# Local scores by quarters of the array, fillers in the first steps only, two weight loads on ScalarE's queue, and another order

## The chip, the cores and the metric

The kernel runs on all 8 cores of one Trainium2 chip. Each core works alone on one half of one of four sequences; nothing is exchanged. The time is the device time in microseconds of the slowest core, lower is better. Engine names: PE is TensorE, DVE is VectorE, ACT is ScalarE, POOL is GpSimd, SP is SyncE, which issues most DMAs.

## What is computed

```python
x = L0_attn_x                      # (4, 512, 128) fp32
xn = _layernorm(x, axis=-1)
x = x + attn(xn) + ffn(xn)
# attn ("main"): 8 heads of 16, causal over all keys, plus a rank-one bias per head; softmax; @ Wout
# ffn ("window"): 2 layers, each:
h = shift_token(x); q, k, v = split(h @ wqkv)      # 8 heads of 64
q = l2norm(q) * qs; k = l2norm(k) * ksc            # then rotary with a decay scale
o = local_attention(q, k, v)                       # windows of 64, each sees itself and the one before
x = x + o @ wo
h = layernorm(shift_token(x)) @ w1 + b1; a, g = split(h)
x = x + (a * gelu(g)) @ w2 + b2
```

## The kernel before, in words

A core holds 512 rows of x in four tiles of 128 and owns 320 rows of the output. The work is cut into small named steps. A table, ORDER, lists them all in one line of sequence, and every engine walks this list from start to end and issues the part of each step that is its own. So ORDER sets the order on each engine, and semaphores (`wait_ge`, `then_inc`) tie the engines together; a step with a star has one of its parts on the other of two engines (for `add`, `norm`, `ropeT`, `v`, `wT` the star means DVE; for `weights` it means POOL). An engine never overtakes: an instruction that waits holds up all that stand behind it.

The window part runs over six numbers n: tiles n = 0, 1, 2 are layer 0, tiles 3, 4, 5 are layer 1. For n = 0 and n = 3 only the upper window of the tile is wanted (one half), and n = 3 is "packed" (its 64 rows of q and of k stand side by side). Tiles 1, 2, 4, 5 are whole, with two halves w = 0, 1. The steps of one tile are:

- `qkv n w`: PE projects q (w = 0), k (w = 1) and v (w = 2). The banks of q and k come from a pool of two, so `qkv 1 0` needs the bank that `rot 0 0` (DVE) has read. ACT squares q and k.
- `rot n w` (L1079, L1084) on DVE multiplies with the rotary tables; `add` (L597), `sums` (L1049) and `newton` (L1058 to L1066) with `log` on ACT give the norm; `norm` (L609) applies it.
- `ropeT n w` (L1290): PE transposes q or k. ACT copies q out of PSUM twice (L879, L880), each copy one half of the partitions, into `bdq`: a 128x128 block per pair of heads that holds head A in one quarter, head B in the opposite one, and zeros in the rest. The zeros were written once by POOL (`clear`, L761).
- `score n w`: one matmul puts the mask into a bank (L1306), then for each of the 4 pairs of heads one fp32 matmul of 128x128 blocks of `bdq` and kT adds the scores (L1315). DVE takes the row maxima (L1106), ACT the exponentials (L901), `weights` divides (reciprocal L1115, product L667).
- `wT`, `pv`, `wo`: transposes (L1325), weights by values (matmuls of 64 columns in the two column halves of the array), and the projection; then `centre`, `var`, `rstd`, `mlp`, `w2` for the second half of the layer.

The main part runs beside it: `geo` (DVE, L1013 to L1024) makes the key weights from Wm, `mqkv` projects, `split` and `get` make bf16 stacks, `mmax` (18 units, DVE reduces L1170) finds the row maxima, `mmaxT` moves them, `mexp` and `mpv` are the exponentials and the weighted values, `mden` the denominators: ACT takes a logarithm and an exponential (L945, L947), DVE one Newton step (L1190, L1193), and `mscale` on POOL multiplies (L801).

`warm i n` issues n fillers: matmuls of zeros with 512 columns into a bank that nobody has begun to use. Before, there are 32: 4 at the start, 12 ahead of the second part of x, and 5, 4, 2 and 5 later.

`stat`, `xn`, `xT`, `xcopy` bring in x, in two parts: part 0 is tile 1 (DMA into xid), part 1 is tiles 2, 3 and 0 (DMA into xtok). DVE takes statistics and normalises, POOL takes the power -0.5, PE transposes, and ACT and DVE copy into xs (shifted) and xT (plain).

In the profile one fp32 matmul is two MATMUL records, one bf16 matmul is one. L1215 is the helper through which nearly all matmuls go.

## Time and profile before

| | |
|---|---|
| time, median of 3 runs | 104.49 us (104.32 to 104.55) |
| the profiled execution | 104.86 us, span of its slowest core 103.1 us |
| span of the cores | 100.9 to 103.1 us |
| PE busy | 94.9 us, 92% of the span |
| DVE busy | 75.5 us, 73% |
| ACT busy | 62.4 us, 61% |
| POOL busy | 46.6 us, 45% |
| chain that ended last | PE 43% of the span, DVE and waits under 1% |

The chain is followed back from the last instruction and here reaches only to 55.88 us. A row of a timeline gives start, length, engine, line and operation, tiles and shapes, and in brackets the idle time just before it with what ended it. Records of one kind that follow each other are merged; a PE record's length includes about 0.17 us in which the next one already runs, so spacings are taken from starts.

### The profile page before, as it was taken

To read this page: it belongs to the slowest core of one execution; us is meant where nothing else is said; L and a number is where in the kernel's file an instruction comes from. 1 tells how busy PE (TensorE), PEld (TensorE's weight loads), DVE (VectorE), ACT (ScalarE), POOL (GpSimd) and SP (SyncE) were. 2 spreads that over 40 slices of the span, in tenths; PEclk is the share of its full clock that TensorE was granted. 3 is DMA by queue.
4 is the path that set the end of the run, shared out by engine and by line. 5 is a ranking of instruction groups with operands and counts; after the bars stand their busy time and mean duration, and the time that the engine had idled before them with its cause. 6 is when DMAs were issued, how large, how long until landed. Compare 5 with 4: busy or idle time off the path is not lost. (4 is left out here: it accounts for less than half of the span.)

```text
span 103.1 us, 2401 instructions; the slowest of 8 cores (100.9 to 103.1 us)
## 1 busy us (share of the span) xinstructions
PE 94.9 (92%) x775; PEld 68.3 (66%) x775; DVE 75.5 (73%) x198; ACT 62.4 (61%) x187; POOL 46.6 (45%) x58
## 2 busy tenths in 40 slices
PE   6139999999999999899999999999999999999990
PEld 1022354564769688687984686369798789968990
DVE  0270959999996995996999989989978653744621
ACT  3112025686998837564432698989999986329410
...
GB/s 62 123 272 301 301 337 311 303 143 153 121 172 83 51 0 6 0 0 0 0 6 0 17 45 0 102 0 10 0 0 3 40 18 6 0 0 0 0 0 64
DMA packets 5490, 7.85 MB, mean 76 GB/s; under 512 B 850, under 2 KB 4066, under 8 KB 5474
## 3 DMA queue, kind: packets, MB, share of 16 engines
...
q8 instruction: 6, 0.10, 0.4%
...
## 5 line engine op out<-in xcount | busy, mean ns | idle before, releaser
L1215 PE MATMUL ps<-Wf,xs 128*128 128x512 f32 (+1 forms) x36 | 18.1, 633 | 1.2 <-DMA Wf<-in_wqkv 1.2
L901 ACT ACTIVATE pw<-ps,wmx 128x128 f32<-128x128 f32 (+1 forms) x40 | 13.9, 368 | 3.9 <-DVE wmx L1106 3.8
L609 POOL TENSOR_TENSOR qk<-qk,rn 128x512 f32<-128x512 f32 x10 | 10.7, 1079 | 7.3 <-DVE rn L1066 7.3
L597 POOL TENSOR_TENSOR qk<-qk,rs 128x512 f32<-128x512 f32 x7 | 9.4, 1337 | 9.2 <-DVE rs L1084 5.2
L667 POOL TENSOR_TENSOR pw<-pw,wrec 128x512 f32<-128x512 f32 (+1 forms) x7 | 6.8, 979 | 13.6 <-DVE wrec L1115 13.6
L1215 PE MATMUL ps<-cb 128*128 128x128 bf16 (+3 forms) x58 | 12.3, 241 | 0.0
L1215 PE MATMUL acc<-spin 128*128 128x512 bf16 x32 | 10.8, 487 | 1.0 <-DVE spin L955 1.0
L1170 DVE TENSOR_REDUCE mmx<-ps 128x1 f32<-128x512 f32 (+2 forms) x18 | 10.6, 624 | 1.0 <-PE ps L1215 0.9
L886 ACT ACTIVATE sq<-ps 128x512 f32<-128x512 f32 x11 | 6.5, 596 | 7.8 <-PE ps L1215 4.7
L1215 PEld LDWEIGHTS ps<-kT,bdq 128*128 128x128 f32 x80 | 10.2, 191 | 1.3 <-issue 1.0
L1215 PE MATMUL ps<-kT,bdq 128*128 128x128 f32 (+1 forms) x80 | 10.6, 275 | 0.0
L938 ACT ACTIVATE pm<-ps 128x320 f32<-128x320 f32 (+2 forms) x18 | 8.4, 511 | 0.6 <-PE ps L1215 0.6
L901 ACT ACTIVATION_READ_ACCUMULATOR pw<-ps,wmx 128x1 f32 x40 | 8.5, 212 | 0.0
L1215 PEld LDWEIGHTS ps<-Wf,xs 128*128 128x128 f32 (+1 forms) x36 | 5.8, 190 | 4.0 <-issue 1.9
L1215 PEld LDWEIGHTS acc<-spin 128*128 128x128 bf16 x32 | 3.8, 120 | 6.8 <-issue 4.7
L1079 DVE TENSOR_TENSOR qk<-ps,rt 128x512 f32<-128x512 f32 x11 | 7.5, 683 | 0.4 <-PE ps L1290 0.3
L1106 DVE TENSOR_REDUCE wmx<-ps 128x4 f32<-128x512 f32 (+1 forms) x10 | 6.6, 660 | 1.6 <-PE ps L1215 1.3
L1215 PE MATMUL ps<-hc,lay 128*128 128x192 f32 (+3 forms) x48 | 7.6, 304 | 0.0
L1084 DVE TENSOR_TENSOR rs<-ps,rt 128x512 f32<-128x512 f32 x11 | 7.5, 678 | 0.0
L1049 DVE TENSOR_REDUCE ss<-sq 128x8 f32<-128x512 f32 x11 | 7.0, 675 | 0.0
L1290 PE MATMUL ps<-xid,qk 128*128 128x128 f32 x44 | 6.6, 277 | 0.3 <-POOL qk L609 0.2
L1215 PEld LDWEIGHTS ps<-hc,lay 128*128 128x128 f32 (+1 forms) x48 | 6.5, 179 | 0.4 <-issue 0.3
...
## 6 DMA issues: line engine op xcount, KB each, us to landing
...
xtok<-in_x SPq DMA_DIRECT2D x1, 192.0 KB, 2.7
```

The source lines that it names most:

```text
L597: eng.tensor_tensor(qk[:, b, hs, :], qk[:, b, hs, :], rs[:, b, hs, :], ALU.add).then_inc(s_sum[w], 1)
L609: eng.tensor_tensor(qk[:, b, hs, :], qk[:, b, hs, :], rn[:, b, hs].rearrange("p (h a) -> p h a", a=1).to_broadcast([P, FH, FD]), ALU.mult) ...
L667: eng.tensor_tensor(pw[:, b, w, :, ks], pw[:, b, w, :, ks], wrec[:, b, NP * w:NP * w + NP].rearrange("p (c a) -> p c a", a=1).to_broadcast ...
L901: act.activation(pw[:, b, w, c, keys_of(n)], src[:, c, :], ACT.Exp, bias=wmx[:, b, k:k + 1], accum_out=wsum[:, b, k:k + 1])\
L938: act.activation(pm[:, k % NPM, 0:wd], bank(st, 0)[:, 0:wd], ACT.Exp).then_inc(s_pm, 1)
L1049: dve.tensor_reduce(ss[:, b, hs], sq[:, b, hs, :], AX.X, ALU.add).then_inc(s_ss, 1 + packed(n))
L1079: dve.tensor_tensor(qk[:, b, hs, :], src.rearrange("p (h d) -> p h d", h=FH), rt[:, l, 2 * w, i:i + 1, :].to_broadcast([P, FH, FD]), ALU.m ...
L1084: dve.tensor_tensor(rs[:, b, hs, :].rearrange("p h (a d) -> p h a d", a=2), src.rearrange("p (h a d) -> p h a d", h=FH, a=2)[:, :, ::-1, : ...
L1106: dve.tensor_reduce(wmx[:, b, NP * w:NP * w + NP], src, AX.X, ALU.max, negate=True)\
L1170: dve.tensor_reduce(mmx[:, hs[0]:hs[-1] + 1, I - TILE0], src, AX.X, ALU.max, negate=True)\
L1215: return pe.matmul(o, a, b, start=start, stop=stop)
L1290: i = pe.transpose(o[:, P * c:P * c + P], qk[:, n % 2, h:h + 2, :].rearrange("p h d -> p (h d)"), identf)
```

## The change

Four things change.

1. Loads: the two DMAs of q and k weights (`Wf`, 256 KB each) leave SP's queue, where they stood third and fourth, and are issued by ACT as its first instructions.
2. Start and order: the statistics of both parts of x come first; the second part's `xT` comes right behind `qkv 0 0`; its plain copy is on ACT (`xcopy 1*`); `geo` stands behind it. Fillers are 11 in a row at the start, and none later (the remaining `warm` steps have a count of 0). Later steps are permuted a little, and stars change: `v 2` from ACT to DVE, `weights 2 0` from POOL to DVE, and `add 2 0` and `add 2 1` exchange DVE and POOL; in layer 1 `weights 3 1` and `weights 5 0` from POOL to DVE, `norm 5 1` from DVE to POOL, `norm 4 1` and `add 5 0` from POOL to DVE, `v 5` and `ropeT 4 1` from DVE to ACT, `wT 4 0` and `wT 5 1` from ACT to DVE, `wT 4 1` from DVE to ACT. `rows` (DVE, L1201) comes earlier.
3. Scores: `bdq` with its zeros becomes `qT` without, filled by one copy of 128 partitions. Each head's product is a matmul of its own on a quarter of the array (64 rows, 64 columns). Whole tiles do both halves in one step: two masks into two banks, then 16 matmuls, where even pairs go to one bank and odd pairs to the other with their heads crossed over.
4. `mden 1` takes one DVE reciprocal of 128x320 instead of the logarithm, exponential and Newton step. `mden 0` stays.

```diff
-stat 0, clear, get 0 0, warm 1 4, xn 0, xT 0, qkv 0 0, get 1 0, xcopy 0, tables 0 0, stat 1, geo, warm 0 12,
+stat 0, warm 0 5, warm 1 6, stat 1, warm 2 0, xn 0, xT 0, warm 3 0, xn 1, qkv 0 0, xcopy 0, get 0 0, xT 1,
+xcopy 1*, warm 4 0, geo, rot 0 0, rot 0 1, tables 0 0, qkv 0 1, tables 0 1, warm 5 0, add 0 0, sums 0,
...
-        bdq = sb("bdq", [P, 2, NP, 2, 2, WIN])
+        qT = sb("qT", [P, 2, NP, 2, WIN])
...
+        def place(n, w, c):
+            return (c & 1, 2 * w + c // 2) if len(windows_of(n)) == 2 else (1, c)
+        def crossed(n, c):
+            return c & 1 if len(windows_of(n)) == 2 else 0
...
         def _(sp):
-            for w in range(2):
-                sp.dma_start(Wf[:, 0, INNER * w:INNER * (w + 1)], wqkv[0, :, INNER * w:INNER * (w + 1)])\
-                    .then_inc(s_wf[w], 16)
...
-                elif kind == "clear":
-                    pool.memset(bdq[:, :, :, :, :, :], 0.0).then_inc(s_bq0, 1)
...
         def _(act):
+            for w in range(2):
+                act.dma_start(Wf[:, 0, INNER * w:INNER * (w + 1)], wqkv[0, :, INNER * w:INNER * (w + 1)])\
+                    .then_inc(s_wf[w], 16)
             act.wait_ge(s_pset, N_PSET)
...
+                elif kind == "xcopy" and starred(st):
+                    act.wait_ge(s_xhi, st[1] + 1)
+                    whole_x(copy, st[1])
...
-                    act.activation(bdq[0:64, n % 2, :, :, 0, :], src[0:64], ACT.Copy).then_inc(s_bdq, 1)
-                    act.activation(bdq[64:P, n % 2, :, :, 1, :], src[64:P], ACT.Copy).then_inc(s_bdq, 1)
+                    act.activation(qT[:, n % 2, :, :, :], src, ACT.Copy).then_inc(s_bdq, 1)
...
+                    if g:
+                        dve.reciprocal(mrec[:, :], sums).then_inc(s_mrec, 1)
+                        continue
...
-                    for c in range(NP):
-                        i = mm(o[:, P * c:P * c + P].rearrange("p (b j) -> p b j", b=2),
-                               bdq[:, n % 2, c, w, :, :].rearrange("p a i -> p (a i)"),
-                               kT[:, c, i0:i0 + other + 1:other, :], False, c == NP - 1)
+                    for w in windows_of(n):
+                        other = NTW if w else NTW - 1
+                        for c in range(NP):
+                            s, e = place(n, w, c)
+                            for a in range(2):
+                                dims, to = slice(FD * a, FD * a + FD), FD * (a ^ crossed(n, c))
+                                q = qT[dims, n % 2, c, w, :]
+                                last = w == 1 and e == NP - 1
...
+                                    i = mm(bank(("score", n, s), 0)[to:to + FD, P * e:P * e + P]
+                                           .rearrange("p (b j) -> p b j", b=2), q,
+                                           kT[dims, c, i0:i0 + other + 1:other, :], False, last)
```

What the table does to the engines is seen best in their instructions. PE from its start, before (spin is the filler's operand, xn the normalised x, Wf the window weights, Wm the main weights):

```order
L1215 MATMUL acc<-spin 128x512 x4
L1232 MATMUL ps<-xid,xn 128x128
L1215 MATMUL ps<-Wf,xs 128x512
L1215 MATMUL acc<-spin 128x512 x12
L1232 MATMUL ps<-xid,xn 128x128 x3
L1215 MATMUL ps<-Wf,xs 128x512 x2
L1215 MATMUL ps<-xT,Wm 128x384
L1215 MATMUL acc<-spin 128x512 x5
```

And now:

```order
L1225 MATMUL acc<-spin 128x512 x11
L1242 MATMUL ps<-xid,xn 128x128
L1225 MATMUL ps<-Wf,xs 128x512
L1242 MATMUL ps<-xid,xn 128x128 x3
L1225 MATMUL ps<-Wf,xs 128x512 x2
L1225 MATMUL ps<-xT,Wm 128x384
L1225 MATMUL ps<-Wf,xs 128x512 x3
```

The twelve fillers between the two transposes of x are gone from that place, and so are the five before tile 1's projections.

DVE at the same place, from the statistics of part 1 to the second `rot`, before (bst: statistics, wdot to Wk2: `geo`, qk and rs: `rot`):

```order
L975 BN_STATS bst<-xtok 128x6 x3
L979 BN_AGGR bag<-bst 128x2 x3
L981 TENSOR_SCALAR vpe<-bag 128x3
L1013 TENSOR_TENSOR wdot<-Wm,sm 128x24
...
L1024 TENSOR_TENSOR Wk<-Wk,wgd 128x8x3
L986 TENSOR_SCALAR xn<-xtok,bag,rsx 128x128 x3
L1079 TENSOR_TENSOR qk<-ps,rt 128x512
L1084 TENSOR_TENSOR rs<-ps,rt 128x512
L1005 COPY xT<-ps 128x256
L1005 COPY xT<-ps 128x128
L994 COPY xs<-ps 64x256
L1079 TENSOR_TENSOR qk<-ps,rt 128x512
```

And now:

```order
L993 TENSOR_SCALAR vpe<-bag 128x3
L998 TENSOR_SCALAR xn<-xid,bag,rsx 128x128
L1006 COPY xs<-ps 64x128
L1009 COPY xa<-ps 64x1
L998 TENSOR_SCALAR xn<-xtok,bag,rsx 128x128 x3
L627 COPY xT<-ps 128x128
L1006 COPY xs<-ps 64x256
L1019 TENSOR_TENSOR wdot<-Wm,sm 128x24
...
L1030 TENSOR_TENSOR Wk<-Wk,wgd 128x8x3
L1085 TENSOR_TENSOR qk<-ps,rt 128x512
L1090 TENSOR_TENSOR rs<-ps,rt 128x512
L1085 TENSOR_TENSOR qk<-ps,rt 128x512
```

Both parts of x are done ahead of `geo`, and nothing stands between the two `rot` steps of tile 0.

## Rows read from the trace of the kernel before

**Rows 1.** The cores: span and mean granted TensorE clock.
```profile
core 0: 101.8 us, clock 1.000
core 4: 103.1 us, clock 1.000
```
**Rows 2.** The chain that ended last, core 4: start, length, what.
```profile
58.15 8.18 PE ps L1215 x54
92.77 7.93 PE ps L1215 x66
```
**Rows 3.** Five stages: their length, each engine's busy time and records, clock, DMA.
```profile
0.00:14.10 14.10, 9.21 (x23) 3.36 (x24) 5.93 (x28) 2.15 (x3) 5.95 (x16) 1.00 0.81 223
14.10:34.00 19.90, 19.54 (x103) 12.49 (x102) 17.95 (x45) 14.94 (x43) 13.80 (x15) 1.00 0.82 189
38.20:57.90 19.70, 19.18 (x186) 14.72 (x185) 16.84 (x41) 9.85 (x30) 7.54 (x11) 1.00 0.01 2
57.90:84.00 26.10, 26.10 (x241) 19.59 (x239) 22.71 (x56) 24.30 (x83) 14.63 (x13) 1.00 0.10 23
```
**Rows 4.** PE, timeline of the first 18 us.
```profile
7.23 2.07 PE L1215 MATMUL ps<-Wf,xs 128*128 128x512 f32 x2 [1.22 <-DMA Wf<-in_wqkv]
9.09 4.83 PE L1215 MATMUL acc<-spin 128*128 128x512 bf16 x12
13.76 0.49 PE L1232 MATMUL ps<-xid,xn 128*128 128x128 f32 x3
14.08 1.88 PE L1215 MATMUL ps<-Wf,xs 128*128 128x512 f32 x4
16.45 1.25 PE L1215 MATMUL acc<-spin 128*128 128x512 bf16 x5
```
**Rows 5.** DVE, timeline from the first statistics to the last `weights` of layer 0.
```profile
3.63 0.29 DVE L975 BATCH_NORM_STATS2 bst<-xid 128x6 f32<-128x128 f32 x1 [2.48 <-DMA xid<-in_x_first]
10.37 0.18 DVE L1013 TENSOR_TENSOR wdot<-Wm,sm 128x24 f32<-128x24 f32 x1 [2.50 <-DMA Wm<-in_Wqkv]
11.45 0.85 DVE L986 TENSOR_SCALAR xn<-xtok,bag,rsx 128x128 f32<-128x128 f32 x3
12.22 0.68 DVE L1079 TENSOR_TENSOR qk<-ps,rt 128x512 f32<-128x512 f32 x1
12.82 0.68 DVE L1084 TENSOR_TENSOR rs<-ps,rt 128x512 f32<-128x512 f32 x1
17.05 1.27 DVE L1049 TENSOR_REDUCE ss<-sq 128x8 f32<-128x512 f32 x2
32.05 0.35 DVE L1035 TENSOR_TENSOR sm<-sm,ps 128x2 f32<-128x2 f32 x4 [0.66 <-PE ps L1215]
40.80 0.18 DVE L1115 RECIPROCAL wrec<-wsum 128x4 f32<-128x4 f32 x1 [1.03 <-ACT pw L901]
43.46 0.17 DVE L1115 RECIPROCAL wrec<-wsum 128x4 f32<-128x4 f32 x1
```
**Rows 6.** PE, timeline: a half tile's scores, the first two groups of a `pv`, a packed projection.
```profile
75.51 1.05 PE L1215 MATMUL ps<-kT,bdq 128*128 128x128 f32 x8
38.58 0.34 PE L1215 MATMUL ps<-pT,ve 128*64 128x64 f32 x4
38.75 0.29 PE L1215 MATMUL ps<-pT,va 128*64 128x64 f32 x4
54.68 1.08 PE L1215 MATMUL ps<-Wf,xs 128*64 128x512 f32 x4
```
**Rows 7.** ACT, groups by line and form: the two copies of q.
```profile
L880 ACT ACTIVATE bdq<-ps 64x512 f32<-64x512 f32 x5 | 3.0, 593 | 0.1
```
**Rows 8.** DVE, groups by line and form: the small reciprocals, half of the Newton step.
```profile
L1115 DVE RECIPROCAL wrec<-wsum 128x4 f32<-128x4 f32 x10 | 1.7, 173 | 2.0 <-ACT pw L901 1.8
L1190 DVE SCALAR_TENSOR_TENSOR ps<-ps,mr 128x320 f32<-128x320 f32 x2 | 1.0, 500 | 3.1 <-ACT mr L947 3.1
```
**Rows 9.** DMA issues: KB each, median us to landing.
```profile
Wm<-in_Wqkv SPq DMA_DIRECT2D x1, 192.0 KB, 6.8
```

More of the change, by code:

```diff
@@ L175 @@
-mexp 0 8, ropeT 3 0, mpv 0 1, mpv 0 2, mpv 0 3, mexp 1 0, rot 5 1, mexp 1 1, mcopy 0, newton 5, mexp 1 2,
-norm 5 0, mexp 1 3, ropeT 4 0, ropeT 4 1*, mexp 1 4, exp 3 1, score 3 1, add 5 1*, mpv 1 0, mexp 1 5,
-ropeT 5 0, norm 5 1*, weights 3 1*, score 4 0, ropeT 5 1*, score 4 1, weights 4 0*, score 5 0, wT 3 1*,
-score 5 1, exp 4 0, exp 4 1, weights 4 1*, v 5*, weights 5 0*, exp 5 0, weights 5 1, qkv 5 2, exp 5 1, wT 4 0,
-pv 3, mpv 1 1, mexp 1 6, wT 4 1*, fold 1, wT 5 0*, mexp 1 7, wT 5 1, mden 0, pv 4, pv 5, wo 1 0, wo 1 1,
@@ new lines @@
+log 0, warm 8 0, newton 1, qkv 1 0, v 1, norm 0 1, qkv 1 1, qkv 1 2, split 0, add 1 0, log 1, ropeT 0 0,
+rot 2 0, add 1 1*, norm 1 0, warm 9 0, qkv 2 0, mqkv 1, ropeT 0 1, qkv 2 1, get 0 1, mqkv 2, rot 2 1, norm 1 1,
+add 2 0, ropeT 1 0, split 1, score 0 1, sums 2, ropeT 1 1, add 2 1*, exp 0 1, log 2, newton 2, qkv 2 2,
+exp 1 0, get 0 2, warm 10 0, weights 0 1*, warm 11 0, get 1 1, get 1 2, score 1 0, score 1 1, exp 1 1, bias 0,
+v 2*, warm 12 0, wT 0 1*, weights 1 0, ropeT 2 0, pv 0, weights 1 1, norm 2 0, ropeT 2 1*, exp 2 0, wT 1 0*,
@@ new lines @@
+norm 2 1, wT 1 1*, score 2 0, score 2 1, pv 1, weights 2 0, exp 2 1, mmax 0 0, mmax 0 1, weights 2 1*, wo 0 0,
+mmax 0 2, wT 2 0, mmax 0 3, centre 0 0, mmax 0 4, wT 2 1, mmax 0 5, mmax 0 6, var 0 0, mmax 0 7, pv 2,
+mmax 0 8, rstd 0 0, mmax 1 0, wo 0 1, mmax 1 1, mmax 1 2, mlp 0 0 0, fold 0, mmax 1 3, warm 13 0, mlp 0 0 1,
+mlp 0 0 2, centre 0 1, tables 1 0, mmax 1 4, mmax 1 5, w2 0 0, var 0 1, mmax 1 6, mmax 1 7, mmax 1 8, qkv 3 0,
+tables 1 1, rstd 0 1, qkv 3 2, v 3, warm 14 0, qkv 4 0, mmaxT, sums 3, rot 3 0, mlp 0 1 0, mlp 0 1 1, add 3 0,
@@ new lines @@
+ropeT 5 1*, norm 5 0, weights 3 1, rows, norm 5 1, weights 4 0*, score 5 0, mpv 1 0, weights 4 1*, score 5 1,
+exp 5 0, wT 3 1*, weights 5 0, mscale 0, fold 1, qkv 5 2, wT 4 0*, weights 5 1, mpv 1 1, exp 5 1, v 5, wT 4 1,
+pv 3, mexp 1 6, wT 5 0*, wT 5 1*, mden 0, pv 4, pv 5, wo 1 0, mexp 1 7, wo 1 1, centre 1 0, mexp 1 8,
+centre 1 1, var 1 0, mcopy 1, mpv 1 2, mpv 1 3, rstd 1 0, var 1 1, mden 1, mlp 1 0 0, mlp 1 0 1, rstd 1 1,
+mlp 1 0 2, outx 0, outx 1, mlp 1 1 0, out0 0, out0 1, mlp 1 1 1, mlp 1 1 2, out 0, out 1, mscale 1
@@ L482, in last_read @@
             if kind == "ropeT":
-                return (s_kT, a + 1) if u[2] or packed(a) else (s_bdq, 2 * a + 2)
+                return (s_kT, a + 1) if u[2] or packed(a) else (s_bdq, a + 1)
             if kind == "score":
@@ L612, in norm, with whole_x @@
                 ALU.mult).then_inc(s_qk[w], 1)
+        def whole_x(copy, g):
+            at = 0
+            for c, n in X_RUNS[g]:
+                copy(xT[:, c:c + n], bank(("xT", g), 0)[:, at:at + n]).then_inc(s_xT, 1)
+                at += n
         def keys(eng, copy, st):
@@ L938, in _ @@
                     act.activation(pm[:, k % NPM, 0:wd], bank(st, 0)[:, 0:wd], ACT.Exp).then_inc(s_pm, 1)
-                elif kind == "mden":
+                elif kind == "mden" and not st[1]:
                     g = st[1]
@@ L1295, in _ @@
                     _, n, w = st
+                    whole = len(windows_of(n)) == 2
+                    if whole and not w:
+                        continue
                     l, t = tile_of(n)
                     i0 = t - TILE0
-                    wait_emptied(pe, st, 0)
-                    o = bank(st, 0)
+                    units_of = [("score", n, s) for s in range(2)] if whole else [st]
+                    for u in units_of:
+                        wait_emptied(pe, u, 0)
                     pe.wait_ge(s_masks, 16)
-                    m = (WIN1 if i0 else WINF) if w else WINE
```

74 lines of the change are left out of this document (29 added, 45 removed).

## The prediction

> **What bounds the kernel now.** I read the spans of the cores first [rows 1]: 103.1 us for the slowest core, 101.8 for another, so the reader should keep in mind that about a microsecond of the time belongs to one core. The profiled execution took 104.86 us, 1.8 beyond its span of 103.1; the median of the runs is 104.49, 0.37 less. I make the sum on the trace and take it off the median.
>
> Then the chain of waits [rows 2]. It is PE and nothing else from 58 us to the end: in that part a microsecond less of PE work is a microsecond less of time, if the other engines follow. The chain does not reach back further, so for the first part I took the stages [rows 3]. From 14.1 to 34.0 PE is busy 19.54 of 19.90 us, which looks like the same bound. It is not: 3.46 us or so of it are 16 fillers (216 ns each, see the five of 1.25 us in [rows 4]), placed where PE had to wait. DVE is busy 17.95 of 19.90 with no filler at all. So up to 34 us DVE carries the time, fed by PE. From 38.2 to 57.9 PE (19.18 of 19.70) and DVE (16.84) stand nearly level, and from 57.9 to 84 PE 26.1, ACT 24.30 and DVE 22.71 of 26.1 do.
>
> The first 14 us show the costliest place [rows 4, 5]. Twelve fillers run from 9.09 to 13.9, 4.83 us, at 0.43 us each or so: the lower of TensorE's two levels (1.2 GHz; 512 columns later take 0.22, the 2.4 GHz level), though the clock column shows 1.00 throughout. Part 1 of x was normalised on DVE at 12.3, and its transposes start only at 13.76, behind the fillers. DVE meanwhile waits 2.50 us for Wm, does `geo` from 10.37, the normalising at 11.45, `rot 0 0` until 13.4, and `rot 0 1` is over only at 17.05.
>
> **Start and order.** Before, 6.68 us pass on DVE from the start of `geo` (10.37) to the end of `rot 0 1` (17.05) [rows 5]. Now x is finished ahead of `geo`, and its plain copy is on ACT. What remains is `geo` itself, 1.08 us (10.37 to 11.45), and four products of 512 columns. Each is recorded with 0.68 us, at a spacing of 0.60 (12.22 to 12.82 between the two of `rot 0 0`): 2.40. Sum 3.48, a gain of 3.2 us. Its cover: statistics, normalising and copies of both parts must fit between the landing of x and that of Wm. They are about 4 us of DVE and POOL work in a row, part 0 lands at 3.6 us, and Wm at 10.37; part 1 would be in xs at about 9.5. There is 0.9 us to spare.
>
> The loads: SP issues Wm 0.9 us earlier (two issues of 0.45 us each are gone), and Wm took 6.8 us to land [rows 9] in a stage where the DMA engines are busy 81% and move 223 GB/s [rows 3]. The bytes ahead of it are the same. Between nothing and 0.9 us I take 0.2, since the queue is limited by its bytes. On the other side 512 KB now compete with the first part of x; if x comes 0.5 us later the spare time takes it.
>
> After `rot 0 1` DVE runs without a gap in the old trace until 31.4, and then waits 0.66 for PE and 1.03 for ACT [rows 5]. These waits come from PE's fillers and from the second half's score; with 11 to 16 fillers fewer ahead of them and both halves scored in one step, I take 1.3 of the 1.7 as gone. Late next is DVE itself. It also gets more to do: `v 2` and `weights 2 0`, two operations of about 0.65 us, 1.3 us. At the last `weights` of layer 0 (43.46) the gain is 3.2 + 0.2 + 1.3 - 1.3 = 3.4 us.
>
> From there to the end of the stage at 57.9 DVE and PE are both near their limit. PE no longer has score 2 1 in this stretch, DVE has two `mmax` reductions more. Bounds: nothing, and the 1.8 us that DVE still stands idle in the stage (19.70 - 16.84 = 2.86, less the 1.03 already counted) [rows 3]. I take 0.6, near the lower end as PE is busy 97%. Gain at layer 1's start: 4.0 us.
>
> **The fillers.** 32 become 11, all before x is there (4.7 us at the lower level, from 0.98 to 5.7), so they cost PE 0.1 us at the most ahead of the first transpose. The 12 and the 16 are not a gain of their own: they are what made room for the gain above. What they bought is the clock. If PE's level falls back between 9 and 13 us, where it now has two or three short steps to do, each record of 512 columns costs 0.43 more: [rows 4] show two at 2.07 us and four at 1.88. Six such records lie on DVE's path before PE is dense again, 2.6 us, of which DVE's own work covers about half.
>
> **Scores in quarters.** A half tile's 8 records take 1.05 - 0.17 = 0.88 us, 0.11 each [rows 6], so a whole tile 1.76. Now there are 32 records with the same 128 columns and a quarter of the array each. What the trace shows is two column halves at once: four full records of 512 columns take 1.88 - 0.17 = 1.71 us [rows 4], four on 64 columns of the array 1.08 - 0.17 = 0.91 [rows 6]. And four records of `pv` take 0.12 us, 0.03 each [rows 6]. Row halves at once are in no row. Bounds for one score record: 0.11 (alone) and 0.028 (four at once). I take 0.03, the spacing that `pv` sustains with a stationary operand of 64 columns for each record, so 0.96 us, and 0.2 for going into the tiled form and out (the first group of `pv` is 0.05 longer than the second; twice that on each side): 1.16 against 1.76, 0.6 less per whole tile. Tiles 4 and 5 lie on the chain: 1.2 us. Tile 3 gains 0.1 by the same sum. Tiles 1 and 2 are in the stage that DVE binds, and their gain is already in the waits above.
>
> The array's tiles write to banks, and here head A and head B of a pair write to one bank, in different halves of its partitions. The Trainium skill, page "TensorEngine Tiling (Array Packing)", section "Restrictions and Gotchas", says that different row tiles cannot use the same PSUM bank at the same time. No run here shows it yet; under it two products would run at a time instead of four, and the sum would be that of the first rival below instead of mine.
>
> **ACT and DVE in layer 1.** The two copies of q (0.59 each [rows 7]) become one: 1.55 us less on ACT for three tiles, 0.6 more from the exchanged stars. 24.30 becomes 23.4 in the stage. DVE gets `weights 3 1` (0.3), `weights 5 0` (0.7), `add 5 0` (0.6) and `rows` (0.6), and gives away 0.6 net: 22.71 + 1.6 = 24.3. PE needs 26.1 - 1.3 = 24.8. DVE at 98% will not follow without waits, so of the 1.3 us I count 1.0.
>
> **mden 1.** Before, DVE waits 1.5 us for ACT's two functions and then takes 1.0. The reciprocal of 320 columns isn't in the trace. Lower bound 0.50, the product of that size [rows 8]. Upper: 4 elements take 173 ns, as much as a product of 24 (184 ns [rows 5]); if that hid six times the work for each element, 6 x 0.33 + 0.17 = 2.2 us. Both ends are under 2.5, so the time is unchanged; PE has 3 us of other work there. Taken: 0.5 and no gain, as the chain ends on PE's own matmuls.
>
> The Trainium skill, page "VectorE: DVE Perf Modes", section "First, the fixed hardware budget", says that a reciprocal runs an iterative divide with a repeat count of 8. An estimate by that page is 8 x 0.33 + 0.17 = 2.8 us, some 0.3 later than before on DVE, and still beside PE's work; the row of 173 ns cannot tell, it is all fixed cost.
>
> **Sum.** 4.0 + 1.0 = 5.0 us off 104.49 gives 99.5 us.
>
> **The rivals.**
> 1. Row halves take turns. Then a score record costs 0.055, a whole tile 1.76 + 0.2, 0.8 more than I took; tiles 4 and 5 lose 1.6, tile 3 about 0.3, tiles 1 and 2 some 0.2 beyond their cover. 101.6 us. For it: no row shows row halves together. Against: the heads are crossed over two banks, so four products at once never meet in one quarter of a bank.
> 2. DVE becomes the bound of layer 1. If it keeps the 3.4 us of waits it had (26.1 - 22.71) beside 24.3 of work, the stage takes 27.7, 1.6 more than before: 104.49 - 4.0 + 1.6 = 102.1 us. For it: 98%. Against: many of its waits were for PE, which has less to do.
> 3. The early stage gives less: the level falls back (1.3 us net, above) or x and Wm land later. 101.0 us. For it: PE's gaps around 10 us. Against: the 11 fillers and dense work from 12 us on.
> 4. More than I took: all of DVE's 1.8 us of waits go, Wm lands 0.9 earlier: 97.5 us.
> 5. Slower: quarter products don't overlap at all. A record costs 0.11, a whole tile 3.5 + 0.2, 2.5 more than I took, four times 10.0, tiles 0 and 3 together 1.2 more, and DVE's waits cover 0.9: 99.5 + 10.3 = 109.8 us. It decides from 5.0 us over 160 records, about 31 ns more than 0.03 each, 61 ns. Against it speak the column halves of [rows 6].
>
> **How the numbers follow.** The forecast (98.6 to 100.4) has 45%, rival 1 15%, rival 2 13%, rival 3 10%, rival 4 12%, rival 5 5%. Low 97.4 and high 102.2 leave out half of rival 4, a part of rival 2 and rival 5, some 17%. A measurement of this kernel tells 0.2% from no change. Cases 1 to 4 are all faster, with small tails to no change: faster 0.93, same 0.02, slower 0.05.
>
> **What would show it.** `rot 0 1` ends on DVE near 13.7 us; if `geo` starts later than 10.4, the loads are to blame. The last `weights` of layer 0 comes near 40 instead of 43.46. 512 columns take 0.22 us from 13 us on, else rival 3. A whole tile's 32 score records take about 1.0 us from first to last start; 1.8 is rival 1, 3.5 is rival 5. Layer 1 from `mmaxT` to the end takes 41.8 us instead of 42.8, and PE shows no waits for DVE above 0.3 us, else rival 2. The reciprocal of 320 columns is between 0.5 and 2.8 us. The forecast is wrong if the time is over 100.4 or under 98.6.

## The result and the profile after

The changed kernel takes 106.82 us (median of 4 runs, 106.76 to 106.92), beside 104.41 for the kernel before in the same job: 1.0235 times as long, 95% interval 1.021 to 1.026. It is 2.4 us slower, and I had forecast 5.0 us faster. In some executions the cores of one die, or of both, show a lower granted clock and the time is longer; the times and ratios given here leave these executions out. The profiled execution took 106.8 us. The cores of after, span and mean granted clock:

```profile
core 4: 105.0 us, clock 0.984
core 5: 102.8 us, clock 0.967
```

The clock was 1.000 on both cores of [rows 1]; now no core has it in this execution. The same stages as [rows 3], core 4 of after (length, busy time and records of PE, weight loads, DVE, ACT, POOL, then clock, DMA share, GB/s):

```profile
0.00:14.10 14.10, 9.13 (x20) 3.63 (x21) 4.92 (x25) 3.08 (x6) 5.19 (x17) 1.00 0.81 216
14.10:34.00 19.90, 16.55 (x114) 9.56 (x112) 19.39 (x49) 12.85 (x41) 12.35 (x12) 1.00 0.83 182
38.20:57.90 19.70, 18.46 (x206) 14.17 (x206) 16.57 (x38) 9.21 (x29) 6.57 (x10) 1.00 0.01 2
57.90:84.00 26.10, 24.60 (x268) 16.02 (x267) 23.39 (x62) 22.87 (x80) 10.35 (x9) 1.00 0.08 18
```

PE, which was full in the fourth stage, now has 1.5 us of holes in it. Less work on the engine that "bounds" came back as waiting. DVE, timeline of the start, core 4 (answers to [rows 5]):

```profile
5.00 0.29 DVE L987 BATCH_NORM_STATS2 bst<-xid 128x6 f32<-128x128 f32 x1 [3.84 <-DMA xid<-in_x_first]
7.65 0.68 DVE L987 BATCH_NORM_STATS2 bst<-xtok 128x6 f32<-128x128 f32 x3 [1.96 <-DMA xtok<-in_x]
8.79 0.34 DVE L998 TENSOR_SCALAR xn<-xid,bag,rsx 128x128 f32<-128x128 f32 x1
13.01 0.43 DVE L1006 COPY xs<-ps 64x256 f32<-64x256 f32 x1 [1.52 <-PE ps L1242]
13.47 0.18 DVE L1019 TENSOR_TENSOR wdot<-Wm,sm 128x24 f32<-128x24 f32 x1
17.09 1.27 DVE L1055 TENSOR_REDUCE ss<-sq 128x8 f32<-128x512 f32 x2
```

x lands at 5.0 instead of 3.6. The first `xn` waits until the second part, at 7.65, has had its statistics too, since both now stand ahead of it. `geo` starts at 13.47, and not because of Wm: x is late. On this core the first `sums` comes at 17.09, before at 17.05. PE beside it (answers to [rows 4, 6]):

```profile
0.98 4.87 PE L1225 MATMUL acc<-spin 128*128 128x512 bf16 x11 [0.98 <-DVE spin L967]
9.28 0.45 PE L1242 MATMUL ps<-xid,xn 128*128 128x128 f32 x1 [3.43 <-DVE xn L998]
10.29 2.04 PE L1225 MATMUL ps<-Wf,xs 128*128 128x512 f32 x2 [0.56 <-DVE xs L1006]
20.87 0.66 PE L1300 MATMUL ps<-xid,qk 128*128 128x128 f32 x4 [1.59 <-POOL qk L618]
29.03 0.59 PE L1225 MATMUL ps<-cb 128*128 128x512 bf16 x2
29.56 1.10 PE L1225 MATMUL ps<-kT,qT 64*64 64x128 f32 x32
30.59 1.36 PE L1225 MATMUL ps<-sm,lay 128*128 128x1 f32 x12
32.70 0.63 PE L1353 MATMUL ps<-xid,pw 128*128 128x128 f32 x4 [0.75 <-POOL pw L683]
```

The fillers end at 5.85, and PE then stands for 3.43 us. The quarter products themselves are as fast as forecast: 32 in 1.10 - 0.17 = 0.93 us, 0.029 each. After the waits of 1.59 and 0.75 us the level falls: core 4 of after by stretches, the same columns:

```profile
28.00:32.00 4.00, 3.95 (x52) 2.69 (x49) 3.80 (x12) 2.32 (x11) 2.29 (x3) 1.00 1.12 161
32.00:36.00 4.00, 3.02 (x27) 2.45 (x28) 3.85 (x12) 3.78 (x18) 2.56 (x3) 0.76 1.07 131
36.00:40.00 4.00, 4.00 (x69) 3.39 (x69) 2.53 (x4) 0.00 (x0) 0.00 (x0) 0.82 0.24 30
```

The level is down earlier too. From the transpose of part 0 to those of part 1 PE takes 2.84 us on core 4 (9.28 to 12.12), and 2.8 by the median of the cores. In a_wf_sp (below), where x is on time, core 4 takes 1.79 us for the same work (5.76 to 7.55), since its two products of 512 columns need about half the time of those at 10.29 above:

```profile
6.62 1.10 PE L1224 MATMUL ps<-Wf,xs 128*128 128x512 f32 x2 [0.56 <-DVE xs L1005]
```

So about 1.0 us is lost to the lower level on the way to `geo`. The clock column shows it on seven cores of after, with 0.50 to 0.73 from 8 to 12 us; on core 4 it stays at 1.00, though the records are as slow.

The two loads on ACT's queue are issued in the same microsecond as those of x, core 4 of after:

```profile
0.72 0.90 ACTq L815 DMA_DIRECT2D Wf<-in_wqkv  x2
0.73 0.39 SPq L692 DMA_DIRECT2D xid<-in_x_first  x1
1.18 0.43 SPq L693 DMA_DIRECT2D xtok<-in_x  x1
```

The DMA issues of core 4 (KB each, median us to landing), after:

```profile
Wf<-in_wqkv ACTq DMA_DIRECT2D x2, 256.0 KB, 5.5
xtok<-in_x SPq DMA_DIRECT2D x1, 192.0 KB, 6.5
xid<-in_x_first SPq DMA_DIRECT2D x1, 128.0 KB, 4.2
```

and before:

```profile
xtok<-in_x SPq DMA_DIRECT2D x1, 192.0 KB, 2.7
xid<-in_x_first SPq DMA_DIRECT2D x1, 128.0 KB, 2.9
```

The second part of x needs 6.5 us instead of 2.7 on this core; the medians over the eight cores are 5.45 and 3.05. The chain of waits, which before reached back only into the second half, now begins with that transfer (core 4 of after; start, length, what):

```profile
1.18 6.45 DMA xtok<-in_x
7.65 0.69 DVE bst L987 x3
```

To see where the time went in all kernels I take the times of three events, each the median over the 8 cores of one profiled execution. S is the start of the first `sums` on DVE (`rot 0 1` has just ended). L0 goes from there to ACT's first `mexp` (the rest of layer 0). L1 goes from there to the start of DVE's first addition for the output, `out 0` (tile yo; layer 1 and most of the tail); the expectations below call this event DVE's last product.

| kernel | S | L0 | L1 | ratio to before (95%) |
|---|---|---|---|---|
| before | 15.69 | 45.42 | 37.67 | 1 |
| after | 16.34 | 45.88 | 39.01 | 1.0235 (1.021 to 1.026) |
| a_newton | 16.49 | 45.89 | 39.33 | 1.028 (1.019 to 1.037) |
| a_wf_sp | 13.48 | 45.36 | 38.88 | 1.002 (0.998 to 1.006) |
| a_stat_late | 15.49 | 45.73 | 38.92 | 1.012 (1.004 to 1.020) |
| a_three | 13.93 | 45.79 | 39.28 | 1.002 (0.997 to 1.007) |
| b_wf_act | 16.70 | 45.42 | 37.66 | 1.010 (1.006 to 1.013) |
| a_fill | 16.62 | 44.78 | 38.93 | 1.014 (1.012 to 1.016) |
| a_wf_sp_fill | 13.38 | 45.01 | 38.88 | 0.987 (0.980 to 0.994) |
| b_quarters | 15.38 | 48.37 | 38.40 | 1.047 (1.039 to 1.055) |
| b_halfq | 16.07 | 46.02 | 38.58 | 1.016 (1.013 to 1.019) |
| f_halfq | 13.41 | 45.62 | 41.14 | see below |
| f_blocks | 13.31 | 45.39 | 41.08 | 1.011 (1.005 to 1.016) |
| new0_old1 | 13.30 | 46.25 | 38.47 | 0.999 (0.995 to 1.003) |
| b_new1 | 15.62 | 45.10 | 40.98 | 1.031 (1.025 to 1.037) |
| b_new1_bias | 15.56 | 45.42 | 40.82 | 1.029 (1.025 to 1.033) |
| b_recip | 15.66 | 45.43 | 37.74 | 1.000 (0.997 to 1.003) |
| f_old1 | 13.41 | 45.17 | 38.39 | 0.985 (0.979 to 0.991) |
| best_blocks | 13.66 | 45.37 | 37.66 | 0.980 (0.971 to 0.990) |
| best_mixed | 13.82 | 45.15 | 37.66 | 0.976 (0.972 to 0.979) |

After against before: +0.65, +0.46, +1.34, together 2.45, beside a measured difference of 2.41. Forecast: -3.4, -0.6, -1.0. So of the 7.4 us between forecast and measurement 4.05 are in S, 1.06 in L0 and 2.34 in L1.

The border between L0 and L1 moves with the order. b_new1 (below) has the start and layer 0 of before, and yet an L0 of 45.10: the new order of layer 1 puts the first `mexp` 0.32 us earlier. In a kernel with that order about 0.3 us of L1 were in L0 before.

### The profile page after: what moved, and what is told of

Read it like the earlier page. It is cut to its first block, busy times and chain, and to the rows that moved or that the text cites. A ratio compares the mean times of both kernels' runs of the same rounds, so it can differ in the third digit from the quotient of the medians.

```text
span 104.9 us, 2502 instructions; the slowest of 8 cores (102.8 to 105.0 us)
## 1 busy us (share of the span) xinstructions
PE 90.9 (87%) x834; PEld 62.8 (60%) x834; DVE 77.7 (74%) x199; ACT 58.6 (56%) x181; POOL 40.0 (38%) x53
## 4 chain that ended last, share of the span: by engine, by line
PE 37%; DVE 22%; issue 19%; POOL 10%; DMA 6%; ACT 3%; SPq 0%; DVEq 0%; POOLq 0%; ACTq 0%
PE ps L1225 31%; DMA xtok<-in_x 6%; DVE rs L1090 4%; DVE qk L1085 4%; POOL qk L618 3%; DVE ss L1055 3%; PE ps L1300 2%; PE ps L1353 2%; DVE mrec L1196 2%; POOL pw L683 2%; POOL lay L786 2%; DVE qk L606 2%; ACT pw L915 1%; POOL qk L606 1%; ACT sq L900 1%
## 5 line engine op out<-in xcount | busy, mean ns | idle before, releaser
L1225 PE MATMUL ps<-Wf,xs 128*128 128x512 f32 (+1 forms) x36 | 19.1, 656 | 2.0 <-DVE rs L1090 1.2
L1225 PE MATMUL ps<-cb 128*128 128x128 bf16 (+3 forms) x58 | 11.7, 242 | 0.0
L606 POOL TENSOR_TENSOR qk<-qk,rs 128x512 f32<-128x512 f32 x6 | 7.6, 1270 | 7.4 <-DVE rs L1090 7.4
L683 POOL TENSOR_TENSOR pw<-pw,wrec 128x512 f32<-128x512 f32 x4 | 4.1, 1039 | 14.4 <-DVE wrec L1121 14.4
L1300 PE MATMUL ps<-xid,qk 128*128 128x128 f32 x44 | 7.6, 303 | 2.0 <-POOL qk L618 2.0
L940 ACT ACTIVATE gl<-ps,sm 128x192 f32<-128x192 f32 (+3 forms) x12 | 4.7, 395 | 7.4 <-PE ps L1225 7.2
L1300 PEld LDWEIGHTS ps<-xid,qk 128*128 128x128 f32 x44 | 5.2, 151 | 4.3 <-POOL qk L618 3.5
L1353 PE MATMUL ps<-xid,pw 128*128 128x128 f32 x40 | 6.3, 293 | 0.8 <-POOL pw L683 0.8
L1225 PEld LDWEIGHTS ps<-cb 128*128 128x128 bf16 x58 | 5.6, 98 | 2.1 <-issue 1.8
```

Source lines behind the costliest of these rows:

```text
L606: eng.tensor_tensor(qk[:, b, hs, :], qk[:, b, hs, :], rs[:, b, hs, :], ALU.add).then_inc(s_sum[w], 1)
L1225: return pe.matmul(o, a, b, start=start, stop=stop)
L1300: i = pe.transpose(o[:, P * c:P * c + P], qk[:, n % 2, h:h + 2, :].rearrange("p h d -> p (h d)"), identf)
L1353: i = pe.transpose(o[:, P * c:P * c + P], pw[:, n % 2, w, c, :], identf)
```

## The experiments: the start

**a_wf_sp**, the loads back on SP's queue:

```diff
-            for w in range(2):
-                act.dma_start(Wf[:, 0, INNER * w:INNER * (w + 1)], wqkv[0, :, ...])
             sp.dma_start(xtok[:, :, :], x).then_inc(s_x, 16)
+            for w in range(2):
+                sp.dma_start(Wf[:, 0, INNER * w:INNER * (w + 1)], wqkv[0, :, ...])
```

> The changed kernel with the two weight loads back on SP's queue behind x. Theory 'start': x lands near 3.3 us instead of 4 to 5 and part 1 before 5, geo starts about 1.5 us earlier, time 105.3 (104.8 to 105.8). Rival 'level' (fillers missing, TensorE at 1.2 GHz around 8 to 12 and 32 us): the start moves but the time does not, 106.5 to 107.

Measured: 104.48 us, 2.3 us less than after; S falls by 2.86. The 1.0 us of the lower level near 10 us is a part of this: with x on time the products follow the fillers closely, and only core 6 still shows a lower clock there. The issue of core 4 in this run:

```profile
xtok<-in_x SPq DMA_DIRECT2D x1, 192.0 KB, 2.9
```

**a_stat_late** leaves the loads on ACT and takes one step of the order back: `stat 1` behind `xT 0`.

> The changed kernel with the statistics of part 1 behind the transposes of part 0 (order only; loads stay on ACT's queue). Theory 'start': the first normalising no longer waits for part 1, but part 1's own chain is as late, so geo starts 0 to 1 us earlier, 105.8 to 106.8. Rival 'level': no change, 106.6 to 107.

Measured: 105.74 us, 1.1 less than after, S 0.85 earlier. So the late x costs twice, once by landing late and once because its statistics stand ahead of part 0's `xn`.

**a_newton** puts the old Newton step of `mden 1` back.

> The changed kernel with the old mden 1 (logarithm, exponential, Newton step) in place of the reciprocal of 320 columns, which took 2.16 us. Theory 'start' (x arrives late and its statistics hold up the first normalising; the rest follows): the reciprocal is worth 0.2 us or less, 106.6 to 106.9. Rival 'reciprocal' (it holds up DVE's gelu products in the tail): 0.6 to 1.2 us faster, 105.6 to 106.2.

Measured: 107.6 us, 0.8 more than after and above both ranges. Its runs spread from 106.9 to 108.3 and the two intervals overlap, so the 0.8 us are not certain, and no run explains them; a gain there is none. The row of the reciprocal in after:

```profile
94.32 2.16 DVE L1196 RECIPROCAL mrec<-ps 128x320 f32<-128x320 f32 x1 [0.37 <-PE ps L1225]
```

**a_three** makes all three edits.

> The changed kernel with all three: old mden 1, weight loads on SP's queue, statistics of part 1 behind part 0's transposes. Theory 'start': geo begins when Wm lands, near 10.3 us, rot 0 1 ends near 14, and most of what the prediction counted comes back: 102.5 to 104.0. Rival 'level' or 'layer 1' (the new order of layer 1 costs the time): 105.0 to 106.5 though the start is early.

Measured: 104.50 us, as a_wf_sp, and in neither range: the theory said 102.5 to 104.0. With x on time the other two edits bring nothing: S is 13.93 instead of 13.48. It shows too that a start 1.8 us earlier than before ends in the time of before: the rest of the kernel loses what the start gains.

**b_wf_act** makes the same edit of the loads the other way round, on the kernel before.

> The kernel before with one edit: the two loads of the q and k weights are issued by ACT as its first instructions. Theory (the half megabyte now travels beside x and delays it): the first statistics start 1.2 us later (4.3 instead of 3.1), but in this order the second part of x isn't waited for and fillers cover it, so the sums of the first tile start 0.3 to 1.2 us later and the time is 104.6 to 105.6, ratio 1.003 to 1.012. Rival (the late x hurts only the new order, which has put everything of x at the front): ratio 0.997 to 1.002. Second rival (the earlier load of the main weights starts the key weights sooner, a gain as I predicted): below 0.996.

Measured: 105.27 us, S 1.0 later, L0 and L1 to within 0.01 us those of before. The theory holds, and its size is 1.0 us in an order that doesn't wait for part 1 of x, against 2.3 in the new one. `geo` starts 0.7 us earlier in it (9.26 instead of 9.97): Wm does land earlier, as I had said, and it is worth nothing, as x is later.

## The experiments: the level and the fillers

**a_fill** changes nothing of after but the counts of two `warm` steps (and the place of one): 6 fillers ahead of `ropeT 0 0`, 3 ahead of `wT 0 1`.

```diff
-... log 0, warm 8 0, newton 1, ..., log 1, ropeT 0 0, ..., warm 12 0, wT 0 1*
+... log 0, newton 1, ..., log 1, warm 8 6, ropeT 0 0, ..., warm 12 3, wT 0 1*
```

> The changed kernel (106.82 us) with nothing changed but nine fillers: 6 ahead of the first transposed q of tile 0 and 3 ahead of the first transposed weights. The loads stay on ACT. Theory (the level's falls are a cost of their own, 1.0 to 1.5 us, that adds to the 2.3 of the loads): 105.3 to 106.0, ratio 1.009 to 1.017, no fall of the level behind 20 us. Rival (the fillers help only when x is early, since otherwise the falls come between 8 and 16 us, ahead of them): 106.4 to 107.2, ratio 1.020 to 1.028.

Measured: 105.77 us, 1.05 less than after, L0 1.1 shorter. All eight cores still show the lower clock between 8 and 16 us and none shows it later, and L0 is 44.8 us on all of them. **a_wf_sp_fill** does it with the loads on SP.

> The changed kernel with the two loads back on SP (as in the run a_wf_sp, 104.54 us), and besides 6 fillers put where TensorE waits 1.6 to 2 us for the first normed q of tile 0, and 3 where it waits 0.75 for the first weights. Theory (the fall of the level near 27 us, seen on five of eight cores, follows these waits and costs such a core 0.9 to 1.7 us): no core shows a fall between 15 and 40 us, sums to the first main exponential take 44.8 us on all cores, and the time is 103.2 to 103.9, ratio 0.988 to 0.995. Rival (the fillers stand in the way of the products behind them and the fall is as cheap): 104.4 to 105.2, ratio 1.0 to 1.008.

Measured: 103.10 us, 1.4 less than a_wf_sp, and 1.3% faster than before. Core 2 in a_wf_sp, PE's wait and two stretches:

```profile
17.01 0.66 PE L1299 MATMUL ps<-xid,qk 128*128 128x128 f32 x4 [2.00 <-POOL qk L618]
28.00:32.00 4.00, 3.01 (x27) 2.23 (x27) 3.93 (x12) 3.42 (x18) 2.69 (x3) 0.66 0.78 136
32.00:36.00 4.00, 4.00 (x74) 3.39 (x76) 2.60 (x6) 0.35 (x1) 0.00 (x0) 0.91 0.34 43
```

and core 2 in a_wf_sp_fill:

```profile
28.00:32.00 4.00, 3.42 (x37) 2.56 (x36) 3.93 (x12) 3.36 (x18) 2.20 (x3) 1.00 0.65 129
32.00:36.00 4.00, 3.54 (x74) 2.41 (x71) 2.65 (x5) 1.31 (x8) 0.00 (x0) 1.00 0.02 6
```

Nine fillers fill waits of PE, and the clock stays at 1.00 (the 2.4 GHz level). In a_wf_sp the three cores without a fall had an L0 of 44.8 us, the five with one 45.6 to 46.4. A fall costs such a core 0.8 to 1.6 us, and the slowest core counts. Six of the fillers stand in the wait of 1.6 to 2.0 us, three in the one of 0.75; they went in together, so which of the two waits the fall needs is not shown.

## The experiments: quarter products

**b_quarters** is the kernel before with the new scores alone (joined halves, one copy of q, no `clear`), in the old order but for one thing: in each whole tile `score n 1` stands right behind `score n 0`, where the old list has other steps between them.

> The changed kernel with the order, the fillers, the loads and the Newton step of the kernel before: only the quarter products and the one copy of q (no cleared blocks) are new. Theory (quarters gain, the new order and loads lose): each whole tile's scores take 1.16 instead of 1.76 us, two such tiles are on the path of layer 1, ACT has about 0.6 us less a tile: 102.4 to 103.4 us, ratio 0.980 to 0.992, and layer 1 (first mexp to the last product of DVE) takes 36.5 to 37.2 instead of 37.7 us. Rival (the quarters gain nothing where they stand, as other engines set the pace; or joining both halves of a tile into one step costs what it saves): 104.2 to 104.8, ratio 0.998 to 1.005.

Measured: 109.33 us, ratio 1.047, the largest loss of all. Both my theory and its rival fall. DVE (core 0) in this kernel:

```profile
30.65 1.29 DVE L1113 TENSOR_REDUCE wmx<-ps 128x4 f32<-128x512 f32 x2 [1.33 <-PE ps L1221]
```

and in the kernel before, on the same core:

```profile
29.46 0.66 DVE L1106 TENSOR_REDUCE wmx<-ps 128x4 f32<-128x512 f32 x1
```

PE (core 0) at that place, the mask in before, and then masks and products in b_quarters:

```profile
28.10 0.38 PE L1215 MATMUL ps<-cb 128*128 128x512 bf16 x1
```

```profile
28.99 0.59 PE L1221 MATMUL ps<-cb 128*128 128x512 bf16 x2 [0.84 <-issue]
29.51 1.10 PE L1221 MATMUL ps<-kT,qT 64*64 64x128 f32 x32
```

The first half's maximum starts at 30.65, not 29.46, and behind it the exponentials, the sums, the weights. Two things make these 1.19 us. From the mask to the maximum it takes 1.66 us instead of 1.36: even pairs go to one bank and odd pairs to the other, so no bank is done before the last product. The larger part, 0.89 us, lies ahead of the masks. The joined step needs both of its banks at once, and by the turn of the banks in this list the second is the one that holds tile 0's scores. ACT reads these until 28.89 (core 0):

```profile
28.66 0.23 ACT L914 ACTIVATION_READ_ACCUMULATOR pw<-ps,wmx 128x1 f32 x1
```

Not all of the loss is on every core. The medians (S -0.3, L0 +2.9, L1 +0.7) make 3.4 us. Cores 3 and 4 of the profiled execution, both with a clock of 0.984, had an L0 of 49.7 instead of 48.2 and were its slowest; the rest of the loss is theirs. PE itself has less to do: in layer 1 (core 1) from the first `mexp` to the first product with `wo`, before and then b_quarters:

```profile
60.90:86.30 25.40, 25.40 (x280) 19.16 (x277) 19.58 (x46) 22.86 (x78) 14.72 (x13) 1.00 0.08 18
```

```profile
63.70:89.80 26.10, 24.41 (x319) 16.61 (x318) 19.62 (x45) 21.26 (x75) 14.74 (x13) 1.00 0.07 17
```

1.0 us less work on PE, and 1.7 us of waits that weren't there: the stretch is 0.7 us longer.

**b_halfq** keeps the quarter products but scores each half by itself into its own bank, in the old order.

```diff
-            return (c & 1, 2 * w + c // 2) if len(windows_of(n)) == 2 else (1, c)
+            return (w, c)
-            return c & 1 if len(windows_of(n)) == 2 else 0
+            return 0
```

> The kernel before with its order, loads and Newton step, and quarter products with one copy of q, but each half of a tile stays a step of its own with its own mask and bank, heads not crossed (as b_quarters, without the joining of the halves). Theory (the joining is what costs 4 to 5 us in b_quarters: the first row maximum of tile 1 starts 1.2 us later, since it now waits for both masks and 32 products): 103.3 to 104.6 us, ratio 0.990 to 1.003, first row maximum of tile 1 as early as before (29.5). TensorE's 16 products of a half take 0.06 us each, no less than the 8 before. Rival (quarter products themselves, or the single copy of q which is ready only as a whole, cost): 106 us or more, ratio over 1.015.

Measured: 105.95 us, ratio 1.016. The joining cost 3.4 us, as the theory says: 2.2 in L0 on most cores (48.2 against 46.0), the rest on the cores with a fall, and nothing in L1 (38.40 against 38.58). But 1.6 us remain, which the theory didn't foresee. PE (core 1):

```profile
28.21 0.38 PE L1221 MATMUL ps<-cb 128*128 128x512 bf16 x1
28.52 1.09 PE L1221 MATMUL ps<-kT,qT 64*64 64x128 f32 x16
29.54 1.36 PE L1221 MATMUL ps<-sm,lay 128*128 128x1 f32 x12
```

From the mask to the step behind the products it takes 1.33 us. The blocks of before take 1.10 in most such steps (the 8 products 0.89, the mask 0.21), 1.29 in this one. Sixteen products on two quarters of the array take 0.92, no less than the eight whole ones, and going in and out of the tiled form adds 0.1 on each side. The nine such steps of the kernel take 12.0 us instead of 10.3 on core 1, and the packed step of tile 3 takes 0.81 instead of 1.04: together 1.5 us more of PE, about what the kernel lost.

**f_halfq** and **f_blocks** put the question in the new order, with the loads on SP and the fillers (a_wf_sp_fill, 103.10): each half by itself in quarters, and the old blocks with two copies and a step per half.

> The run a_wf_sp_fill (103.10 us) with each half of a tile scored by itself into its own bank (quarter products, heads not crossed). Theory (joining delays the first half's softmax by 0.6 to 1.2 us a tile and so costs more than TensorE's 0.8 us a tile): 102.0 to 102.9 us, ratio 0.977 to 0.986; first main exponential to DVE's last product 37.6 to 38.4 us instead of 38.9. Rival (in the new order, written for joined halves, the joining saves TensorE time and costs nothing): 103.4 to 104.6, ratio 0.991 to 1.003.

> The order, loads, fillers and reciprocal of a_wf_sp_fill (103.10 us), with the scores of the kernel before: two copies of q into 128x128 blocks with zeros, cleared once by POOL behind the statistics, and a step per half. Theory (quarter products joined cost what they save): 102.4 to 103.6 us, ratio 0.981 to 0.993. Rival (the quarter products and the saved copy are a gain in the new order, it is only the order of before that they don't fit): 104.0 to 105.5, ratio 0.997 to 1.012.

Measured: f_blocks 105.53 us. f_halfq has a single time, 106.71 us, and so no ratio; its L0 and L1 are from that run. In this order joined quarters are 2.4 us faster than blocks and some 3.6 faster than separate quarters, so the theories fall; f_halfq lies above its rival's range too. L1 says where: 38.88 against 41.08 and 41.14. 1.3 us of the 2.2 are PE's saving in tiles 4 and 5. And with blocks PE waits for DVE's copy of kT ahead of a half tile's products (core 0 of f_blocks), a wait that core 0 of a_wf_sp_fill doesn't have:

```profile
74.51 1.13 PE L1222 MATMUL ps<-kT,bdq 128*128 128x128 f32 x8 [0.89 <-DVE kT L633]
```

(From the first mask to the step behind, the rows of after give 30.59 - 29.03 = 1.56 us a tile; two blocks' steps take 2.20.)

## The experiments: the order of layer 1

**new0_old1** is a_wf_sp with the old order from `mmaxT` on.

> The changed kernel with the two loads back on SP, the new order up to mmaxT, and from there the order of the kernel before (with its stars; a whole tile's two score steps stay together). Theory (the new order of layer 1 loses what the quarter products gain): first main exponential to DVE's last product takes 36.5 to 37.9 us instead of 38.9, so 102.4 to 103.6 us, ratio 0.981 to 0.994. Rival (layer 1 is long for another reason: the quarter products, the joined halves or the reciprocal): 38.5 to 39.2 us for that part, 104.2 to 105.0, ratio 0.998 to 1.006.

Measured: 104.33 us, ratio 0.999; L1 38.47, as the rival said. With joined quarters L1 is 0.4 shorter in the old order of layer 1 than in the new, not 1.3 or more, and 0.3 of that is only the border that moved. The profiled execution had falls of the level, so its L0 is long.

**b_new1** is the kernel before with only the new order of layer 1.

> The kernel before with one edit: from mmaxT on, its list of steps is the changed kernel's (with its stars); scores by blocks, Newton step, start and fillers as before. Theory (the new order of layer 1 loses by itself, and the joined quarter products regain a part): layer 1 (first main exponential to DVE's last product) takes 40.5 to 41.5 us instead of 37.7, the time is 107.0 to 108.0, ratio 1.026 to 1.036. Rival (the loss in f_blocks comes from the reciprocal or from entering layer 1 in another state): 37.7 to 39 us there, ratio under 1.012.

Measured: 107.51 us, 3.4 more than before, L1 40.98: the order alone, with its stars, costs all that. PE (core 1) in b_new1:

```profile
76.21 1.13 PE L1215 MATMUL ps<-kT,bdq 128*128 128x128 f32 x8 [0.89 <-DVE kT L625]
82.75 0.68 PE L1215 MATMUL ps<-pT,va 64*64 64x64 f32 x16 [0.74 <-ACT pw L901]
```

and in the kernel before, where these two never wait:

```profile
78.90 0.68 PE L1215 MATMUL ps<-pT,va 64*64 64x64 f32 x16
```

The `pv` of tile 3 comes 3.9 us later. As I read the new list, it spends main units (`mexp`) ahead of the scores, and few are left for PE between the scores and their softmax; no run tests this. DVE isn't full there. In the five microseconds ahead of its copy of kT it waits four times for PE, 0.33 to 0.41 us each (core 1 of b_new1).

**b_new1_bias** moves one step back, `bias 1` behind `log 3`.

> The run b_new1 (107.51 us: the kernel before with the new order of layer 1) with one step moved back: bias 1, twelve one-column products of TensorE (1.2 us) and DVE's sum, stands behind log 3 again instead of ahead of tile 4's transposes. Theory (the new order starts the scores 1.3 us later because these products and DVE's steps stand ahead of them, with fewer main units left to cover the softmax): the first scores of tile 4 start 1.0 to 1.4 us earlier and the time is 106.0 to 106.8, ratio 1.018 to 1.026. Rival (DVE's chain sets the scores' start, and the products lie beside it): 107.2 to 107.8, ratio 1.029 to 1.035.

Measured: 107.7 us against 107.51, no gain. The theory falls; both waits are still there, 0.89 and 0.73 us (core 2):

```profile
75.83 1.13 PE L1215 MATMUL ps<-kT,bdq 128*128 128x128 f32 x8 [0.89 <-DVE kT L625]
```

Which of the other moves or stars costs the 3.4 us stays open.

**b_recip** is the kernel before with the reciprocal alone.

> The kernel before with one edit: the main denominators of group 1 by one DVE reciprocal of 128x320 instead of ACT's logarithm and exponential and DVE's Newton step. The reciprocal takes 2.16 us, but DVE waited 1.6 us for ACT there and then took 1.0. Theory: no change, ratio 0.997 to 1.003. Rival (it is 0.4 to 0.5 us of the tail, as the new tail is that much longer): ratio 1.004 to 1.006.

Measured: 104.16 beside 104.14 us, ratio 1.000. The theory holds.

## A version that beats both

**best_blocks** joins what the stages recommend: the new start with the loads on SP, nine fillers, blocks, the old order of layer 1, the Newton step. **f_old1** is the same with joined quarters in both layers. **best_mixed** has joined quarters in layer 0 and blocks in layer 1.

> The new order up to mmaxT with the loads on SP and the nine fillers, the order of before from there, scores by blocks as before (cleared once), Newton step. Theory (the losses are one by one in the loads, in the missing fillers and in the order of layer 1): 2.3 us less at the start, nothing in layer 0, layer 1 as before (37.7): 101.8 to 102.6 us, ratio 0.976 to 0.984. Rival (layer 1 takes longer when it is entered from the new layer 0): over 103.5.

> As best_blocks, but with the joined quarter products in both layers. Theory (joined products suit only the order they were planned with; in the old order of layer 1 they lose 0.7 us, in layer 0 they gain 0.4): 102.2 to 103.2 us, ratio 0.980 to 0.990, layer 1 38.3 to 38.6 us. Rival (with TensorE's 1.2 us saved and the level kept they win once all else is right): below 101.8.

> The run best_blocks (0.9804 of before) with joined quarter products and one copy of q for the tiles of layer 0 only; layer 1 keeps blocks and its old order. Theory (the gains are those read by stage: joined products give 0.4 in the new layer 0 and lose 0.7 in the old layer 1): 101.2 to 101.9 us, ratio 0.971 to 0.979, and layer 1 takes 37.7 us. Rival (joined products gain nothing in layer 0; the 0.4 was the scatter of two runs): 102.0 to 102.5, ratio 0.979 to 0.984.

Measured: ratios 0.980, 0.985 and 0.976 (102.08 us against 104.46 for the last; best_blocks has two times only, 101.70 and 102.68). The first two came out as the theories say, and so did the last by its ratio (0.971 to 0.979); its time lies 0.2 above the range of the theory. L1 is 37.66 with blocks and 38.39 with joined quarters. In layer 0 joined quarters gain 0.2, and best_mixed's interval overlaps that of best_blocks, so this last step isn't certain.

## Why the prediction was wrong

- **Both parts of x ready ahead of Wm, with 0.9 us to spare (3.2 us).** The step that failed first, and the dearest: 2.3 us, about 1.0 of it by the lower level near 10 us, which the late x brought with it. I let the 512 KB on ACT's queue compete with x at a price of 0.5 us, covered by the spare time. The trace of core 4 shows 1.4 us for part 0 and 3.8 for part 1 (6.5 against 2.7; 2.4 by the medians over the cores), and nothing covers them once all of x stands ahead of `geo`. With the loads undone S is 2.2 us earlier than before, not 3.4. Most of that remainder, 0.96 us, is my choice of core: the 6.68 us from `geo` to the end of `rot 0 1` were those of core 4, the slowest, and the median over the eight cores is 5.72. The stretch itself takes 3.76 us in a_wf_sp, forecast 3.48. Core 1 of before has its first weights at 6.19 (core 4: 7.23, [rows 4]) and part 1's transposes at 11.92 (13.76). PE, core 1 of before:

```profile
6.19 2.08 PE L1215 MATMUL ps<-Wf,xs 128*128 128x512 f32 x2 [0.74 <-DMA Wf<-in_wqkv]
11.92 0.49 PE L1232 MATMUL ps<-xid,xn 128*128 128x128 f32 x3
```

- **Wm 0.9 us earlier, worth 0.2.** It did come earlier where tested (0.7 us, b_wf_act), and was worth nothing.
- **Waits of layer 0 (1.3 gained, 1.3 added), then 0.6 more.** Forecast L0 -0.6, measured +0.46; a_fill -0.64. Of these 0.64 about 0.3 is only the border that moved, so without falls of the level layer 0 gained about 0.3 us, half of the forecast. f_old1 agrees, with the new layer 0 and the old order behind it (45.17 against 45.42). The step that failed is that the level would stay up behind 12 us: the forecast had no term for a fall, and the missing fillers cost 1.05 us. Rival 3 had a fall and the late x at 1.5 us together; the runs show 1.05 and 2.3. Its fall was the one near 10 us, which came and is about 1.0 of the 2.3. The one that cost 1.05 us sets in after 28 us, behind the waits of 1.6 and 0.75 us, and stands in no term and no rival.
- **Score quarters.** A record at 0.029 us (taken 0.03), a tile 1.56 us instead of 2.20, 0.64 less (forecast 0.6). Right, and rival 1 and rival 5 are out. The Trainium skill, page "TensorEngine Tiling (Array Packing)", section "Restrictions and Gotchas", says that different row tiles can't use the same PSUM bank at once. Here head A and head B of a pair write to one bank from different row tiles, each into its own half of the partitions, and 0.029 is a quarter of the 0.11 of a whole product. So I read that all four ran together, though no run times a quarter product alone. The rule would have made it 0.055, so it did not hold in this form here, and the measurement decides.
- **What that saving is worth in layer 1 (1.0 us).** The step was that "a microsecond less of PE work is a microsecond less of time, if the other engines follow". They didn't. The saving has a price, that no half is done before the whole: in the old order of layer 1 joined quarters make L1 0.73 us longer than blocks (f_old1 38.39, best_blocks 37.66). In the old layer 0 the loss was 2.9 us (L0 of b_quarters), and 0.89 of it is seen at its first whole tile as the wait for the second bank.
- **Layer 1's order.** I counted only DVE's added work, 1.6 us, and gave the permutation itself no price. b_new1, which has permutation and stars together, shows 3.4 us, of which the joined quarters gave back 2.2; how the 3.4 divide between the two is not shown. Rival 2 named about the right size (1.6 more than before; measured 1.34, of which 0.3 is the border that moved) by another mechanism, which was luck: DVE is busy 23.39 of 26.10 us, not full, and PE waits for results of both DVE and ACT. I had no term for a wait that arises because work which used to cover it was moved.
- **mden 1.** 2.16 us, inside my bounds 0.5 to 2.8 and at the 2.2 worked out as the upper one from the small reciprocals, not at the 0.5 that I took; worth nothing, as forecast (b_recip). (2.16 - 0.17) / 320 = 6.2 ns a column, against 0.33 / 320 = 1.0 for a product. The Trainium skill, page "VectorE: DVE Perf Modes", section "First, the fixed hardware budget", has the reciprocal repeat its divide eight times, from which I had estimated 2.8 us; the trace has 2.16, six times a product's time for each column.
